# A fused eight-layer network: rope read from PSUM, a two-instruction Newton step, the first weights loaded first, and the absolute values of the five-bit jobs moved from ACT to DVE

## The chip, the cores and the metric

The kernel runs on all eight cores of one Trainium2 chip. Each core computes an eighth of the rows of the same network; the cores do not talk to each other. The metric is the device time of the slowest core, in microseconds (us). The time before the change is 865.62 us, the median of three runs (864.19 to 866.32).

The engines are called as the profile calls them: PE (TensorE, matrix products; PEld is its weight load), DVE (VectorE), ACT (ScalarE), POOL (GpSimd) and SP (SyncE, which here only issues loads). SBUF is the on-chip memory, PSUM the small memory that PE writes its products to.

## The reference, cut to what matters

64 sequences of 10 tokens with 512 features go through four layers. Each has an attention and a feed-forward part, and the feed-forward part of the first layer has an attention of its own: five attention blocks (L0a, L0f, L1, L2, L3). Each core holds 8 sequences, so 80 rows.

```python
h = tok(x)                                        # 128 -> 512
h = h + L0_attn(layernorm(h))                     # rope, 32 heads of 64, causal
h = h + L0_ffn(layernorm(h))                      # its own attention (16 heads of 128, normed q and k) and 8 experts
h = h + L1_attn(layernorm(h)); h = h + L1_ffn(layernorm(h))
h = h + L2_attn(layernorm(h)); h = h + L2_ffn(layernorm(h))
h = h + L3_attn(layernorm(h)); h = h + L3_ffn(layernorm(h))

def rope(x, cos, sin):                            # in every attention, on q and k
    return x * cos + rotate_half(x) * sin

def mse_quant_dequant(w):                         # L1_ffn: both 512 x 2048 weights, groups of 64
    base = max(amax(|w|), 1e-8) / 15
    for s in linspace(0.4, 1.0, 16):              # 16 candidate scales
        deq = clip(round(w / (base*s)), -15, 15) * base*s
        err = sum((deq - w)**2) per group; keep the scale with the least err
    return deq with the best scale
# L2_ffn: both weights rounded to three values (ternary) by the mean |w| of each group of 64
```

The weights of L1_ffn and L2_ffn are therefore quantised inside the kernel, on every core.

## The kernel before

Two threads of work are merged on each engine. The first, `steps`, is the network itself on the 80 rows: a norm, projections, rope, scores, softmax, mixing, output projection, and so on, layer by layer. It depends on itself from end to end. The second, `quant`, prepares weights: eight five-bit jobs of 128x2048 weights, then twelve ternary jobs of the same size. They need nothing of the first thread, but L1_ffn needs the five-bit weights and L2_ffn the ternary ones.

**What sets the order.** `ORDER` holds one list of numbers per engine (PE, ACT, DVE). They are run lengths: so many slices of `steps`, then so many of `quant`, and so on (function `in_turns`). Each engine takes its instructions strictly in that order, so an instruction that waits holds up all that stand behind it on its engine. SP issues the loads of the weight slabs of the first thread in order, into a ring of five buffers. ACT issues most loads of the second thread (`w_nat`) and all stores.

**A five-bit job.** `Amax` (DVE, L1303 to L1309) takes the largest magnitude of each group and the reciprocal. `Magnitudes` (ACT, L1325) writes the absolute value of all 128x2048 weights into `w_ratio`. `Scaled` (DVE, L1337) divides it by the group's scale. Then come 16 candidates. For each, `Place` (ACT, L1373) writes a rounded 8-bit value, one instruction over 2048 columns; `Differ` (PE, L1398 to L1408) forms the difference in two PSUM halves; `Squared` (ACT, L1426) squares the two halves into `w_err`; `Sum` (DVE, L1445) sums them per group into `errs`. After the 16, `Choose` and `Dequant` (DVE, L1460 to L1493) pick the scale and write the weights back, and `TurnHalf` transposes them on PE, copied by ACT (L1519).

**Rows and rope.** `Rows` multiplies a slab with the normed, transposed rows `xT` on PE into one of two row banks in PSUM (`row_banks`, in turn; L521). ACT copies the bank to a buffer `rows` (L529), and the bank is then free for the next but one projection. `Heads` (DVE) multiplies `rows` by cos (L580) and by sin (L590) and adds the two (L606, or L601 and L604 in L0f). In L0f ACT also squares the bank (L533) for the norm of each head, and DVE multiplies `rows` by a weight first (L576). There are 18 such projections: five in each of L0a and L0f, two in L1, three in each of L2 and L3.

**The root.** `rsqrt` (L371 to L378, DVE) starts from a bit trick and does three Newton steps of three dependent instructions each. It stands in every norm (14 times, on one value per row) and in the head norms of L0f (5 times, on four values per row).

**The start.** SP issues the first four small loads, then the first block of weights (job 0), then the constants, then the slabs. All engines wait for the first four loads. ACT's first instruction is the absolute value of job 0.

## Time and profile before

| | |
|---|---|
| runs | 865.62 us (median of 3) |
| profiled execution | 865.78 us |
| its span, first to last instruction, slowest core | 864.0 us |
| spans of the eight cores | 857.2 to 864.0 us |
| DVE busy | 694.8 us (80%), 953 instructions |
| PE busy | 671.3 us (78%), 2947 instructions |
| ACT busy | 625.0 us (72%), 630 instructions |
| POOL busy | 18.8 us (2%) |
| DMA | 108.53 MB, mean 126 GB/s |

The span is measured on the slowest core from its first to its last instruction; what lies around it is 1.8 us. A group of instructions shows its busy time, the mean length of one in ns, and how long its engine sat idle just before them and for whom. A row of busy time by stretch has, in this order: the stretch, its length, busy us (and instructions) of PE, PEld, DVE, ACT and POOL, the granted clock of TensorE as a share of full speed, the DMA share, and GB/s. Lengths of ACT's instructions overlap a little with their neighbours', so that their sum is above the engine's busy time. The first thread reaches the layers at these times, read at the first moments of each norm: L0a 9 us, L0f 173, its experts 367, L1 521, L1_ffn 592, L2 635, L2_ffn 706, L3 770, L3_ffn 823. The second thread is in its five-bit jobs from 13 to 588 us, and its ternary ones run to about 750.

### The profile page before, as it was taken

How to read it: one execution, taken by the hardware profiler on the slowest of the kernel's cores; microseconds unless marked ns; L12 is line 12 of the kernel's file. 1: busy time of each engine (PE TensorE's matmuls, PEld its weight loads, DVE VectorE, ACT ScalarE, POOL GpSimd, SP SyncE). 2: the span in 40 equal slices, each digit the busy share in tenths (PEclk: the TensorE clock that was granted, in tenths of full speed). 3: DMA queues.
4: the chain of work that ended last, by engine and by line, in shares of the span. 5: the costliest groups of instructions: out<-in, count | busy, mean ns of one | idle time of the engine just before them, and what ended most of it. 6: DMA issues, size and time to landing. Idle time of an engine off the chain costs nothing.

```text
span 864.0 us, 8531 instructions; the slowest of 8 cores (857.2 to 864.0 us)
## 1 busy us (share of the span) xinstructions
PE 671.3 (78%) x2947; PEld 307.4 (36%) x2947; DVE 694.8 (80%) x953; ACT 625.0 (72%) x630; POOL 18.8 (2%) x37
## 2 busy tenths in 40 slices
PE   3996768878756677988999997868965779657678
PEld 1332423323312233333444433343434534324333
DVE  4599997899999999799788779886979989763232
ACT  3899989899989999989999989944655454101101
POOL 6100000000000000000000000000000000000000
PEclk9999998999998999999999999967987588798589
DMA  7951001635230030363565633345986357244054
GB/s 213 318 153 42 2 1 53 196 93 179 72 82 1 1 97 4 98 173 95 143 205 162 180 140 110 98 134 190 255 234 187 110 161 157 67 146 149 3 166 151
DMA packets 41322, 108.53 MB, mean 126 GB/s; under 512 B 12048, under 2 KB 21056, under 8 KB 35520
## 3 DMA queue, kind: packets, MB, share of 16 engines
q1 hardware_dynamic: 16704, 78.63, 30.5%
q10 hardware_dynamic: 24576, 29.36, 11.2%
q8 instruction: 24, 0.39, 0.2%
q14 instruction: 18, 0.15, 0.1%
HBM read 96.28 MB, written 11.70 MB: 125 GB/s over the span
## 4 chain that ended last, share of the span: by engine, by line
DVE 37%; PE 33%; ACT 17%; issue 10%; DMA 2%; SPq 1%; ACTq 1%; DVEq 0%
DVE errs L1445 11%; ACT w_err L1426 9%; PE bank L887 5%; PE bank L1033 5%; PE bank L1159 4%; PE half L1401 4%; PE half L1408 4%; ACT w_int L1373 3%; PE bank L521 2%; PE half L1033 2%; DVE compact L716 2%; PE bank L819 1%; DVE w_nat L1493 1%; DVE masked L712 1%; DVE w_int L1488 1%
## 5 line engine op out<-in xcount | busy, mean ns | idle before, releaser
L1445 DVE TENSOR_REDUCE errs<-w_err 128x32 f32<-128x2048 f32 x128 | 287.9, 2280 | 51.1 <-ACT w_err L1426 50.5
L1426 ACT ACTIVATE w_err<-half 128x1024 f32<-128x1024 f32 x256 | 256.7, 1089 | 24.7 <-PE half L1408 9.4
L1373 ACT ACTIVATE w_int<-w_ratio 128x2048 uint8<-128x2048 f32 x128 | 253.3, 1980 | 4.4 <-DVE w_ratio L1337 4.4
L1401 PE MATMUL half<-w_int,w_err 128*128 128x512 fp8e4 x480 | 150.3, 396 | 77.9 <-ACT w_err L1426 77.6
L1408 PE MATMUL half<-w_int,w_err 128*128 128x512 fp8e4 x512 | 158.6, 393 | 0.0
L1401 PEld LDWEIGHTS half<-w_int,w_err 128*128 128x128 bf16 x480 | 34.1, 99 | 178.0 <-ACT w_err L1426 160.3
L1408 PEld LDWEIGHTS half<-w_int,w_err 128*128 128x128 bf16 x512 | 51.5, 101 | 70.0 <-issue 16.5
L521 PE MATMUL bank<-slab,xT 128*80 128x512 f32 (+4 forms) x152 | 61.3, 539 | 8.4 <-ACT xT L484 4.9
L1033 PE MATMUL bank<-slab,xT 128*80 128x352 f32 (+1 forms) x184 | 64.8, 494 | 1.0 <-ACT xT L484 1.0
L887 PE MATMUL bank<-slab,oT 128*80 128x512 f32 x104 | 56.0, 679 | 1.0 <-ACT oT L826 1.0
L1159 PE MATMUL bank<-slab,hidT 128*80 128x512 f32 (+1 forms) x104 | 48.5, 593 | 0.0
L1033 PEld LDWEIGHTS bank<-slab,xT 128*80 128x80 f32 x184 | 28.2, 156 | 28.6 <-issue 8.2
L1398 PE MATMUL half<-w_ratio,c_ident 128*128 128x512 f32 x64 | 32.4, 631 | 3.8 <-ACT w_nat L1519 2.9
L521 PEld LDWEIGHTS bank<-slab,xT 128*80 128x80 f32 x152 | 23.2, 163 | 32.5 <-issue 22.6
L484 ACT COPY xT<-bank 128x320 f32<-128x320 f32 x9 | 3.9, 431 | 36.7 <-PE bank L475 33.7
L475 PE MATMUL bank<-c_ident,normed_row 80*128 80x80 f32 x36 | 5.3, 281 | 29.4 <-DVE normed_row L449 15.2
L789 PE MATMUL bank<-c_ident,full 80*80 80x80 f32 x88 | 11.8, 283 | 21.0 <-DVE masked L712 12.4
L887 PEld LDWEIGHTS bank<-slab,oT 128*80 128x80 f32 x104 | 17.4, 172 | 28.4 <-issue 24.2
L1566 ACT COPY w_err<-half 128x1024 bf16<-128x1024 bf16 x12 | 12.1, 1011 | 19.7 <-PE half L1560 19.2
L819 PE MATMUL bank<-fullT,vbuf 80*64 80x80 f32 (+2 forms) x224 | 23.2, 303 | 2.2 <-ACT oT L826 2.2
L819 PEld LDWEIGHTS bank<-fullT,vbuf 80*64 80x64 f32 (+2 forms) x224 | 20.3, 170 | 5.7 <-issue 5.2
L1159 PEld LDWEIGHTS bank<-slab,hidT 128*80 128x80 f32 (+1 forms) x104 | 14.5, 150 | 17.9 <-issue 16.2
(235 smaller groups left out, 898.4 us busy)
## 6 DMA issues: line engine op xcount, KB each, us to landing
w_nat<-in_n_L_gu ACTq DMA_DIRECT2D x8, 1024.0 KB, 8.0
slab<-in_moe_d SPq DMA_DIRECT2D x8, 768.0 KB, 5.3
slab<-in_moe_g SPq DMA_DIRECT2D x8, 704.0 KB, 5.0
slab<-in_moe_u SPq DMA_DIRECT2D x8, 704.0 KB, 5.0
slab<-in_L_wo SPq DMA_DIRECT2D x5, 1024.0 KB, 6.8
slab<-in_L0a_wq SPq DMA_DIRECT2D x4, 1024.0 KB, 16.6
slab<-in_L0a_wo SPq DMA_DIRECT2D x4, 1024.0 KB, 5.6
slab<-in_L0f_wq SPq DMA_DIRECT2D x4, 1024.0 KB, 5.9
```

What stands on the lines that cost most here:

```text
L521: i = e.matmul(self.bank[0:T, c:c + n], src[0:kn, k, :], w[0:kn, k, :], start=(k == 0), stop=(k == len(kw) - 1))
L716: e.tensor_reduce(self.c[:, 4 * n:4 * n + 4, :], masked[n][:, :, :].rearrange("p h (s j) -> p h j s", j=SEQ), AX, ALU.add).then_inc(in_ord ...
L819: i = e.matmul(mix_bank.ap[p:p + dp, c * T:(c + 1) * T], vbuf[:, v * dp:(v + 1) * dp], self.turn.g[:, j, :], start=True, stop=True)
L887: i = e.matmul(self.bank[0:T, :], oT[:, self.at + c, :], self.slab.by_depth(D)[:, c, :], start=(self.at + c == 0), stop=(self.last and c = ...
L1033: i = e.matmul(o, x[:, k, :], rhs, start=(k == 0 and x is xs[0]), stop=(k == KC - 1 and x is xs[-1]))
L1159: i = e.matmul(acc_bank.ap[0:T, :], x[0:n, j, :], w[0:n, j, :], start=(self.first and j == 0 and x is xs[0]), stop=(self.last and j == len ...
L1373: e.activation(c.r, c.job.v, ACT.Relu, bias=QMAX, scale=-1.0 / c.n).then_inc(q_placed.sem, 1)
L1398: e.matmul(bank, ident[:, :], c.job.v[:, part], start=True, stop=False)
L1401: e.matmul(bank, minus, c.before.r[:, part].bitcast(F8), start=False, stop=True, skip_group_check=True)
L1408: i = e.matmul(bank, plus, c.r[:, part].bitcast(F8), start=False, stop=True, skip_group_check=c.k > 0)
L1426: e.activation(c.d[:, half * HALF:(half + 1) * HALF], halves[half][:, :], ACT.Square, bias=-QMAX * c.n).then_inc(q_sq.sem, 1)
L1445: e.tensor_reduce(c.job.errs[:, c.k, :], by_group(c.d), AX, ALU.add).then_inc(q_read.sem, 1)
```

## The change

- `Heads` reads the projected rows from the PSUM bank instead of from ACT's copy; ACT's copy goes, except in L1, where the rows are rotated in place. In L0f the product with the weight reads the bank and writes `rows`. The bank is free when DVE has read it.
- `rsqrt` on one value per row keeps -x/2 and does t = y * y * (-x/2) in one instruction whose two scalars are read from memory; a Newton step has two instructions.
- The first block of weights is loaded by ACT before anything else and no longer by SP behind the first four loads; DVE's `Amax` of job 0 stands ahead of the first norm.
- `Magnitudes` is a mask of the sign bit on DVE.
- The wait for the constants (`constants`) stands ahead of the first rope, not behind the first norm.
- All three lists of `ORDER` are new.

```diff
 ORDER = {
     "pe": [
-        8, 9, 2, 4, 4, 4, 4, 4, 2, 4, 5, 4, 3, 4, 4, 7, 2, 3, 8, 5, 3, 5, 3, 4, 4, 4, 3, 8, 4, 8, 3, 5, 3, 5, 5, 4,
+        8, 9, 4, 4, 2, 4, 6, 4, 5, 4, 2, 4, 4, 4, 2, 5, 6, 5, 2, 5, 4, 5, 3, 4, 4, 4, 3, 8, 4, 8, 3, 5, 3, 5, 3, 4,
...
@@ rsqrt
+            one = list(x.shape)[-1] == 1
+            minus_half = newton[:, 0, 1:2]
...
+            if one:
+                e.tensor_scalar(minus_half, x, -0.5, None, ALU.mult).then_inc(in_order.sem, 1)
...
             for _ in range(3):
-                e.tensor_tensor(t, x, y, ALU.mult).then_inc(in_order.sem, 1)
-                e.wait_ge(*in_order.mark())
-                e.scalar_tensor_tensor(out=t, in0=t, scalar=-0.5, in1=y, op0=ALU.mult, op1=ALU.mult).then_inc(in_order.sem, 1)
-                e.wait_ge(*in_order.mark())
+                if one:
+                    e.tensor_scalar(t, y, y, minus_half, ALU.mult, ALU.mult).then_inc(in_order.sem, 1)
+                    e.wait_ge(*in_order.mark())
+                else:
...
                 e.scalar_tensor_tensor(out=y, in0=t, scalar=1.5, in1=y, op0=ALU.add, op1=ALU.mult).then_inc(in_order.sem, 1)
...
@@ Rows
-                bank.free = self.squared if square else self.copied
+                bank.free = self.copied
...
@@ Heads
-                tmp.free = rows_step.row.free = self.roped
-                out_.free = self.roped
+                tmp.free = out_.free = self.roped
+                if rows_step.row:
+                    rows_step.row.free = self.roped
+                if not rows_step.copied:
+                    rows_step.bank_buffer.free = self.weighted or self.roped
...
             def view(self):
-                return self.rows.row.ap[:, self.c0:self.c0 + self.nh * self.a["d"]]
+                src = self.rows.row.ap if self.rows.row else self.rows.bank[0:T, :]
+                return src[:, self.c0:self.c0 + self.nh * self.a["d"]]
...
-                e.wait_ge(*self.rows.copied)
+                e.wait_ge(*(self.rows.copied or self.rows.done))
...
-                return Rows([(src, depth, slab.by_depth(c), 0, c)], [slab], [ready], square=head_weight is not None)
+                return Rows([(src, depth, slab.by_depth(c), 0, c)], [slab], [ready], square=head_weight is not None, copied=False)
...
@@ Magnitudes
-            def act(self, e):
+            def dve(self, e):
...
-                e.activation(self.job.v, self.job.w, ACT.Abs).then_inc(q_abs.sem, 1)
+                e.tensor_scalar(self.job.v.bitcast(I32), self.job.w.bitcast(I32), 0x7FFFFFFF, None, ALU.bitwise_and
+                                ).then_inc(q_abs.sem, 1)
...
@@ Start
-            act = pe
+            def act(self, e):
+                jobs[0].start_load(e)
+                self.pe(e)
...
@@ block.sync
-            others.pop(0).start_load(sp)
```

Where the instructions move, at three places. The lists below are the order of one engine's instructions, with the line of the kernel that issues each, what it writes and what it reads.

DVE at the start of the program, before (`gstat` are the maxima of job 0, `h` and `normed_row` the first norm, `w_ratio` the scaled magnitudes):

```order
L1822 TENSOR_TENSOR h<-bank,w_ratio 80x512
L417 BN_STATS stats<-h 80x6
L419 BN_AGGR mv<-stats 80x2
...
L449 TENSOR_SCALAR normed_row<-h,mv,newton 80x512
L1303 TENSOR_REDUCE gstat<-w_nat 128x32
L1305 TENSOR_SCALAR gstat<-gstat 128x32
L1307 RECIPROCAL gstat<-gstat 128x32
L1309 TENSOR_SCALAR gstat<-gstat 128x32
L1337 TENSOR_TENSOR w_ratio<-w_ratio,gstat 128x2048
```

and in the changed kernel:

```order
L1329 TENSOR_REDUCE gstat<-w_nat 128x32
L1331 TENSOR_SCALAR gstat<-gstat 128x32
L1333 RECIPROCAL gstat<-gstat 128x32
L1335 TENSOR_SCALAR gstat<-gstat 128x32
L1851 TENSOR_TENSOR h<-bank,w_ratio 80x512
L427 BN_STATS stats<-h 80x6
...
L459 TENSOR_SCALAR normed_row<-h,mv,newton 80x512
L1351 TENSOR_SCALAR w_ratio<-w_nat 128x2048
L1364 TENSOR_TENSOR w_ratio<-w_ratio,gstat 128x2048
```

The maxima moved ahead of the norm, and the mask (L1351) stands between the norm and the scaling.

PE at the start, before (L521 is the first projection, L1398 and L1408 the first candidate):

```order
L1818 MATMUL bank<-w_ratio,xT 80x512
L475 MATMUL bank<-c_ident,normed_row 128x80 x4
L521 MATMUL bank<-slab,xT 80x512 x2
L1398 MATMUL half<-w_ratio,c_ident 128x512 x2
L1408 MATMUL half<-w_int,w_err 128x512 x2
```

and in the changed kernel:

```order
L1847 MATMUL bank<-w_ratio,xT 80x512
L485 MATMUL bank<-c_ident,normed_row 128x80 x4
L536 MATMUL bank<-slab,xT 80x512 x3
L1425 MATMUL half<-w_ratio,c_ident 128x512 x2
L1435 MATMUL half<-w_int,w_err 128x512 x2
```

Three matmuls of the projection instead of two now stand ahead of the first candidate. (On ACT the first instructions were the table load, the absolute value and the copy to `xT`; now they are the load of job 0, the table load behind the wait for the transposes, and the copy.)

ACT in the L0a projections, before (L1373 and L1426 are the candidates, L529 the row copies, L633 the copies of turned heads):

```order
L1373 ACTIVATE w_int<-w_ratio 128x2048
L529 COPY rows<-bank 80x512
L1426 ACTIVATE w_err<-half 128x1024 x2
L1373 ACTIVATE w_int<-w_ratio 128x2048
L1426 ACTIVATE w_err<-half 128x1024 x2
L529 COPY rows<-bank 80x512
L1373 ACTIVATE w_int<-w_ratio 128x2048
L1325 ACTIVATE w_ratio<-w_nat 128x2048
L1426 ACTIVATE w_err<-half 128x1024 x2
L633 COPY qT<-bank 128x320
```

and in the changed kernel:

```order
L1400 ACTIVATE w_int<-w_ratio 128x2048
L1453 ACTIVATE w_err<-half 128x1024 x2
L1400 ACTIVATE w_int<-w_ratio 128x2048
L1453 ACTIVATE w_err<-half 128x1024 x2
L1400 ACTIVATE w_int<-w_ratio 128x2048
L657 COPY qT<-bank 128x320
L1453 ACTIVATE w_err<-half 128x1024 x2
```

The row copies and the absolute value of job 1 are gone from between the candidates.

## Rows read from the trace of the kernel before

**Rows 1.** Busy time (x instructions) of each engine by stretch, then clock, DMA.

```profile
27.00:96.00 69.00, 57.40 (x259) 23.28 (x260) 61.45 (x66) 68.12 (x66) 0.00 (x0) 1.00 0.41 136
96.00:160.00 64.00, 50.09 (x258) 22.40 (x256) 55.68 (x46) 59.37 (x60) 0.00 (x0) 0.92 0.14 42
160.00:241.00 81.00, 67.09 (x237) 25.02 (x236) 76.35 (x123) 74.70 (x70) 0.00 (x0) 0.98 0.42 127
241.00:308.00 67.00, 40.90 (x184) 16.86 (x182) 65.24 (x74) 61.75 (x57) 0.00 (x0) 0.95 0.13 39
308.00:374.00 66.00, 55.19 (x233) 23.71 (x231) 58.81 (x63) 63.56 (x61) 0.00 (x0) 0.97 0.24 70
374.00:438.00 64.00, 56.13 (x233) 24.61 (x232) 56.56 (x54) 61.48 (x61) 0.00 (x0) 1.00 0.48 137
438.00:505.00 67.00, 65.46 (x255) 28.76 (x254) 54.82 (x40) 65.33 (x66) 0.00 (x0) 1.00 0.57 172
505.00:582.00 77.00, 59.42 (x277) 27.31 (x275) 67.98 (x104) 63.71 (x67) 0.00 (x0) 0.89 0.36 120
582.00:770.00 188.00, 141.22 (x750) 78.21 (x750) 154.98 (x277) 87.54 (x94) 0.20 (x1) 0.80 0.58 166
```

**Rows 2.** The chain of waits of 27 to 96, then 241 to 308 us.

```profile
by line: ACT w_err L1426 28.5%; issue 18.1%; ACT w_int L1373 12.1%; DVE errs L1445 9.7%; PE bank L521 6.2%; PE half L1401 4.1%; PE half L1408 3.8%; DVE compact L716 3.6%; ACT w_ratio L1325 2.6%; DVE masked L712 2.4%; ACT rows L529 2.3%; ACT
by line: DVE errs L1445 48.6%; issue 7.7%; DVE w_nat L1493 3.4%; DVE w_int L1488 3.3%; DVE gstat L1303 3.3%; DVE w_ratio L1337 3.3%; DVE compact L716 3.2%; DVE row_out L601 2.1%; DVE masked L712 2.1%; DVE row_tmp L580 2.1%; DVE rows L576 1.
```

**Rows 3.** Groups of instructions: count, busy us, mean ns, idle before and releaser.

```profile
L1445 DVE TENSOR_REDUCE errs<-w_err 128x32 f32<-128x2048 f32 x128 | 287.9, 2280 | 51.1 <-ACT w_err L1426 50.5
L1325 ACT ACTIVATE w_ratio<-w_nat 128x2048 f32<-128x2048 f32 x8 | 15.8, 1979 | 0.0
```

**Rows 4.** DVE operations by group; from the third on, ns min/median/max.

```profile
L1337 DVE TENSOR_TENSOR w_ratio<-w_ratio,gstat 128x2048 f32<-128x2048 f32 x8 | 18.3, 2286 | 1.4 <-ACT w_ratio L1325 1.3
L1618 DVE TENSOR_SCALAR w_err<-w_err 128x2048 uint16<-128x2048 uint16 x6 | 4.1, 690 | 0.1
L606 DVE TENSOR_TENSOR row_out<-row_out,row_tmp x8: 421/686/689, 34.3 to 793.9; 80x512 f32<-80x512 f32 x7, 80x256 f32<-80x256 f32 x1
L894 DVE TENSOR_TENSOR h<-bank,h x4: 680/684/687, 172.7 to 822.1; 80x512 f32<-80x512 f32 x4
L449 DVE TENSOR_SCALAR normed_row<-h,mv,newton x5: 541/542/543, 12.3 to 825.9; 80x512 f32<-80x512 f32 x5
L449 DVE TENSOR_SCALAR low_q<-low_q,mv,newton x1: 409/409/409, 540.1 to 540.1; 80x256 f32<-80x256 f32 x1
L371 DVE TENSOR_SCALAR newton<-newton x14: 149/149/151, 10.3 to 824.0; 80x1 int32<-80x1 int32 x14
L433 DVE SCALAR_TENSOR_TENSOR newton<-mv x3: 215/216/216, 178.0 to 774.3; 80x1 f32<-80x1 f32 x3
```

**Rows 5.** ACT's row copies, ns min/median/max, first and last start.

```profile
L529 ACT COPY rows<-bank x18: 263/620/733, 30.6 to 792.0; 80x512 f32<-80x512 f32 x14, 80x256 f32<-80x256 f32 x3, 80x128 f32<-80x128 f32 x1
```

**Rows 6.** Instructions of the start in order of time: start us, length us.

```profile
2.56 0.43 SPq L1262 DMA_DIRECT2D w_nat<-in_n_L_pr  x1
8.39 0.69 DVE L1822 TENSOR_TENSOR h<-bank,w_ratio 80x512 f32<-80x512 f32 x1 [1.83 <-PE bank L1818]
10.05 1.28 ACT L1325 ACT_TABLE_LOAD   x1 [10.05 <-DMA w_nat<-in_n_L_pr]
13.68 0.43 ACT L484 COPY xT<-bank 128x320 f32<-128x320 f32 x1 [0.42 <-PE bank L475]
17.14 3.67 PE L521 MATMUL bank<-slab,xT 128*80 128x512 f32 x4 [3.50 <-DMA slab<-in_L0a_wk]
18.50 3.71 ACT L1373 ACTIVATE w_int<-w_ratio 128x2048 uint8<-128x2048 f32 x2 [4.40 <-DVE w_ratio L1337]
23.97 1.02 ACT L1426 ACTIVATE w_err<-half 128x1024 f32<-128x1024 f32 x1 [1.75 <-PE half L1408]
28.07 1.88 PE L521 MATMUL bank<-slab,xT 128*80 128x512 f32 x4
```

43 lines of the change are left out of this document (30 added, 13 removed), and 30 rows, old and new, of the table ORDER.

## The prediction

> **What bounds the kernel now.** I read the page's busy shares first: DVE 80% of the span, PE 78%, ACT 72%, as the table above has them. Such averages hide stages, so the second view is the busy time by stretch, cut where each five-bit job ends [rows 1]. From 27 to 582 us the kernel searches scales for eight blocks of weights, 16 candidates each, and both ACT and DVE are nearly full. Idle time there (stretch less busy) is, for ACT and DVE in turn: 0.9 and 7.5 us (27 to 96), 4.6 and 8.3, 6.3 and 4.6, 5.2 and 1.8 (241 to 308), 2.4 and 7.2, 2.5 and 7.4, 1.7 and 12.2, 13.3 and 9.0. The reader is to see the bound change hands: ACT in the first two stretches, DVE in the third and fourth (the L0f attention, heavy on DVE), ACT with PE beside it in the next three. The third view, the chain of waits of two stretches, says the same: 27 to 96 runs over ACT's squares and placings, 241 to 308 over DVE's error sums with no step of ACT among the large ones [rows 2]. From 582 to 770 us ACT is busy 88 of 188 us and DVE 155; so the search is where ACT's time counts.
>
> In sum DVE waits 50.5 us for ACT's squares over the whole search [rows 3]. That is the wait the change can shorten. DVE, on the other side, gets new work.
>
> **The absolute values.** ACT takes 1.98 us for each of eight [rows 3]. The first ran in a gap at the start, right after the table load at 10.05 [rows 6], so seven count, 13.9 us. DVE gets eight masks over 128x2048 words with one tensor source and an immediate. No row shows that form at four bytes. The normalised rows are a tensor-scalar operation on f32: 542 ns at 512 columns and 409 at 256, so 0.52 ns a column, where a tensor-tensor operation has 2286 ns at 2048 and 687 at 512, 1.04 a column [rows 4]. An int32 operation of one column takes 149 ns. So 149 + 2048 x 0.52 = 1.21 us, if a mask runs at the rate of an f32 multiply; the dear end is 2.28, the rate of a tensor-tensor operation, and the cheap end 0.69, what the mask of 2048 two-byte words takes [rows 4]. I take 1.2, since the two-byte mask shows that a bitwise operation isn't kept at one column per cycle.
>
> The Trainium skill (VectorE: DVE Perf Modes, "Mode 2×_2P") says that a four-byte operation with a single source in SBUF reads through both ports and so gives two results per cycle, while two tensors get one; the two slopes of [rows 4] agree with it, 0.52 and 1.04 ns.
>
> **The row copies.** 16 of the 18 copies of projected rows from PSUM go (those of L1 stay, their rows are rotated in place). Five are in the first stretch, 0.58 to 0.73 us each, 3.3 us; five in the L0f part, where ACT isn't the bound, which I credit with nothing; six in L2 and L3 [rows 5]. In their place DVE reads PSUM itself, in as many operations as before. An operation with a PSUM source took 684 ns at 512 columns, one from SBUF 686 [rows 4], so I charge nothing. In L3 the last copy stands on a path where nothing else runs, and its length is saved, 0.6 us by the median of the copies [rows 5]. In L2 DVE has other work, and I take 0.5. Together -1.1.
>
> The Trainium skill speaks against this edit: VectorE: DVE Perf Modes ("The TRN2 errata") gives a PSUM source 120 cycles of fixed cost and an SBUF source 58. By that rule each of 27 operations that now read PSUM would be an estimated 65 ns longer, 1.7 us over the kernel; by the rows, 684 and 686 ns, nothing is added.
>
> **The Newton step.** A single-column operation takes 0.15 us [rows 4], and with the gap to the next I count 0.19. Three of them make a step, and there are 14 roots of that form (the five with four columns stay as they are). Now two make a step, but one of them reads two scalars from memory. One such scalar costs 0.066 us more (216 ns against 150), two by that 0.28. A root was 0.19 + 9 x 0.19 = 1.90; now 0.19 + 0.16 for the added multiply + 3 x (0.32 + 0.19) = 1.88. So nothing, where counting instructions gives eight for ten. Bounds: 0.4 us less if such a scalar costs nothing, 0.1 more if it costs 0.1; seven roots stand on the path after 582 us: -2.8 to +0.7 [rows 4].
>
> **The start.** Before, the first weights are issued at 2.56 and there at 10.05. DVE begins the first norm at 8.39, and the first placing starts at 18.50, behind norm, group maxima and scaling: 10.1 us of DVE [rows 6]. Now ACT issues that load first, and DVE takes the maxima ahead of the norm. If the load takes its 7.5 us from about 0.7, it is there at 8.2, the mask adds 1.2, and the placing starts at 8.2 + 10.1 + 1.2 = 19.5. PE has more to lose. The maxima are one reduction like an error sum, 2.3, and three small operations, 0.9; so the norm begins at 11.4, 3.0 later, and with it xT, whose copy began at 13.68. ACT's table load of 1.28 us, which used to follow the wait for the weights, now stands behind the transposes. So xT is there at 13.7 + 0.4 + 3.0 + 1.3 = 18.4, after the slab, on which PE's first row matmul began at 17.14. PE then runs three row matmuls instead of two ahead of the first candidate; two took 3.67 there, a third is 1.8 more. Together 3.1 later. Against that, PE works at half rate here (four pieces of the same matmul take 3.67 at 17.14 and 1.88 at 28.07), and part of the first candidate's matmuls will now fall behind the point where it speeds up: 0.9 back, half of what these two rows differ by. So the first square starts 2.2 after 23.97. If the weights land with the first loads at 6.4, the norm is only 1.2 later and it is +0.9; with nothing back +3.1. I take +2.2.
>
> **The sum of the search.** By stretch, in us: 27 to 96, ACT loses 2.0 + 3.3; DVE (61.5 + 1.2) then is close behind, so -4.5. 96 to 160: -1.9. 160 to 241 and 241 to 308, DVE is the bound and gets a mask each: +1.2, +1.2. 308 to 374, the chain goes half over DVE: -0.7. 374 to 438: -1.9. 438 to 505, PE busy 65.5 of 67: -0.6. 505 to 582 has no absolute value: 0. That is -7.2. The new merge starts the L0f attention after 28 sums instead of 33 and spreads its five projections over sums 33 to 64 instead of 38 to 54. So DVE's steps go where DVE idled 8.3 and 7.2 us. ACT's 11.5 us of idle time in the two DVE stretches are what this can reach; I take 2 of them.
>
> -7.2 - 2.0 (merge) - 1.1 (L2, L3) + 2.2 (start) = -8.1. The profiled execution took 865.8 (span 864.0 and 1.8 around it), so 857.7. The median of the runs is 0.2 lower, which changes nothing.
>
> **The rivals.** *Better balance.* The sums' wait of 50.5 us shrinks by nearly all that ACT gives up (13.9 + 6.6) and DVE pays 8.5: 555 us of search become 543, with the start and L2, L3 some -11, and up to 4 more where the merge runs ternary jobs ahead: 851. For it: ACT is idle 37 us in the search, DVE 58, all of it waits for each other. Against it: in the two DVE stretches nothing that ACT gives up comes back, and each gets a mask more.
>
> *The mask at one column per cycle.* 2.3 instead of 1.2 us on DVE: 1.1 more at the start and in the two DVE stretches: 861.
>
> *ACT's time is not worth its length.* PE, the third of the loop, takes over in the late stretches, as its 97 to 98% in 438 to 505 suggest. Then -3.2 goes, and the merge's 2: 863.
>
> *Banks held by DVE* (slower). A row bank was free when ACT had copied it; now it is held until the rope, or the product with the norm's weights, has passed DVE's queue. PE takes its instructions in order, so a projection whose bank is still held stops the candidates behind it. Gaps by the order: in L0a PE reaches the bank three candidates behind the sum that the rope follows, at the fourth query group of L0f two. Two leaves no slack. If six projections each wait for one sum, 2.3 us, that is +13.8: 871.5. From 1.4 us each the gain is eaten up, and the kernel is slower. Against it: one candidate is 3.9 us long, and most gaps are three.
>
> **Chances.** Forecast 0.45 (alone 853 to 862); better balance 0.22; mask at half rate 0.08; ACT's time not worth it 0.15; banks held 0.10. No difference is what lies within 0.3%, 2.6 us, about what a measurement of this kernel can tell: 863.0 to 868.2. Faster takes the forecast but for 0.03, the balance, most of the half-rate case and a third of the fourth: 0.75. Same 0.13, slower 0.12. The range leaves out the held banks and the best of the balance: 848 to 865.
>
> **What would show it.** Right: mask at 1.2 us; ACT's busy time down by 25 us over the span and DVE's up by 9; the error sums' wait for ACT well under 50; a root of 1.9 us still; the first square near 26; the gain complete by the end of the search but for one us. Wrong: a mask of 2.3; PE waiting at the rows' line for a rope; sums that wait as long as before; the tail after the last sum different by more than 3 us, for which I have no step.

## The result, and the profile after

The kernel after takes 856.0 us (median of six runs), the kernel before 866.0 beside it; the ratio is 0.987, with a 95% interval of 0.984 to 0.991. The profiled execution took 855.96 us with a span of 854.2 on the slowest core. The forecast was 857.7. In two of these six runs, and in one of the six beside them, a whole die was some per cent slower; such runs are left out of the ratios and of every number and count below, and without them the two medians are 855.6 and 865.6. The table shows that the total came out of errors of opposite sign. It gives, as means over the eight cores, the times between the starts of single instructions (the first square; the last job's choice of scale; the second moments in front of L3's attention and of its feed-forward part; the last addition to `h`), and the same on core 1, the slowest in both executions.

| us | before, mean | after, mean | core 1: before, after | difference |
|---|---|---|---|---|
| first square starts | 23.9 | 27.4 | 24.0, 27.9 | +3.9 |
| from there to the last choice (the search) | 554.0 | 532.9 | 554.8, 533.9 | -20.9 |
| from there to L3 | 191.8 | 195.4 | 194.5, 195.8 | +1.3 |
| L3's attention | 49.4 | 48.0 | 49.6, 48.7 | -0.9 |
| L3's feed-forward, to the last addition | 37.9 | 40.9 | 37.9, 44.7 | +6.8 |

The times are read to a tenth, so a difference can be 0.1 off. The forecast for the same parts was +2.2 for the start, -9.2 for the search and -1.1 for all behind it. On core 1 they came out as +3.9, -20.9 and +7.2: the search gained 11.7 us more than forecast, and the rest gave 10.0 of them back.

First the page of after: the busy times, the chain that ended last (the third line is the same for the kernel before), and the group rows that answer to [rows 3].

```profile
PE 670.3 (78%) x2947; PEld 310.6 (36%) x2947; DVE 702.4 (82%) x933; ACT 605.6 (71%) x606; POOL 20.0 (2%) x37
DVE 51%; PE 32%; ACT 8%; issue 7%; DMA 1%; SPq 0%; DVEq 0%; ACTq 0%
DVE 37%; PE 33%; ACT 17%; issue 10%; DMA 2%; SPq 1%; ACTq 1%; DVEq 0%
L1472 DVE TENSOR_REDUCE errs<-w_err 128x32 f32<-128x2048 f32 x128 | 287.9, 2279 | 35.5 <-ACT w_err L1453 34.7
L1351 DVE TENSOR_SCALAR w_ratio<-w_nat 128x2048 int32<-128x2048 int32 x8 | 9.8, 1220 | 0.1
```

DVE is the bound to a larger part now: 51% of the chain, where before it had 37%; ACT's share fell from 17% to 8%. DVE's wait for ACT's squares fell from 50.5 to 34.7 us. The mask takes 1.22 us.

The second view is the busy time by stretch on core 1, cut at the eight choices, with the same columns as [rows 1].

```profile
28.00:98.00 70.00, 61.22 (x288) 25.48 (x286) 62.34 (x67) 68.00 (x65) 3.47 (x7) 1.00 0.40 143
98.00:163.00 65.00, 52.68 (x257) 24.02 (x258) 63.23 (x72) 58.57 (x58) 0.00 (x0) 0.97 0.22 70
163.00:230.00 67.00, 51.42 (x190) 18.98 (x189) 65.07 (x79) 62.88 (x56) 0.00 (x0) 1.00 0.31 96
230.00:297.00 67.00, 42.08 (x176) 16.10 (x173) 65.45 (x71) 62.87 (x56) 0.00 (x0) 1.00 0.20 62
297.00:368.00 71.00, 59.37 (x266) 27.68 (x264) 66.18 (x83) 64.56 (x64) 0.00 (x0) 0.95 0.23 71
368.00:430.00 62.00, 56.52 (x236) 26.30 (x236) 57.32 (x55) 59.64 (x60) 0.00 (x0) 1.00 0.47 145
430.00:496.00 66.00, 61.64 (x241) 26.01 (x240) 56.02 (x41) 63.55 (x63) 0.00 (x0) 1.00 0.50 160
496.00:562.00 66.00, 57.10 (x240) 24.95 (x238) 56.92 (x73) 62.12 (x63) 0.00 (x0) 0.95 0.31 112
```

The third job took 81 us before, with 123 DVE instructions in it [rows 1]; now it takes 67 with 79. The network's work that stood there went to its neighbours: job 2 has 63.2 us of DVE work instead of 55.7, job 5 has 66.2 instead of 58.8. Over the whole search, from the first square (24 us before, 28 after) to the last choice (579 and 562), DVE's idle time (the stretches less its busy time) is 41 us, where it was 61, and ACT's busy time is down from 519 to 502.

The chain of waits of the first and the fourth job, to be held against [rows 2]:

```profile
by line: DVE errs L1472 28.7%; issue 11.4%; ACT w_err L1453 8.7%; DVE compact L740 5.3%; PE bank L687 4.9%; PE half L1435 3.7%; DVE masked L736 3.5%; PE half L1428 3.3%; DVE w_ratio L1364 3.3%; DVE gstat L1329 3.1%; ACT w_int L1400 3.0%; DV
by line: DVE errs L1472 41.8%; issue 12.5%; DVE w_nat L1520 3.4%; DVE w_int L1515 3.3%; DVE gstat L1329 3.3%; DVE w_ratio L1364 3.3%; DVE row_out L625 3.1%; DVE row_out L628 3.1%; DVE row_tmp L604 3.1%; DVE gstat L1487 3.0%; DVE rows L599 2
```

In the first job the chain ran over ACT's squares (28.5%) and placings (12.1%); now it runs over DVE's sums. The fourth was DVE's and still is.

The single operations, to be held against [rows 4, 5] (ns min/median/max, first and last start; the third row reads the bank, the fourth the copied rows; the sixth is who waited for the fifth, us and times):

```profile
L376 DVE TENSOR_SCALAR newton<-newton x14: 139/140/141, 15.9 to 807.5; 80x1 f32<-80x1 f32 x14
L381 DVE TENSOR_SCALAR newton<-newton x42: 268/269/270, 16.0 to 808.7; 80x1 f32<-80x1 f32 x42
L604 DVE TENSOR_TENSOR row_tmp<-bank,c_cos_L0a x5: 674/681/687, 33.3 to 69.1; 80x512 f32<-80x512 f32 x5
L604 DVE TENSOR_TENSOR row_tmp<-rows,c_cos_L0f x5: 686/687/689, 178.4 to 293.8; 80x512 f32<-80x512 f32 x5
L599 DVE TENSOR_TENSOR rows<-bank,vecs x5: 676/676/687, 177.7 to 293.1; 80x512 f32<-80x512 f32 x5
  PE bank L536: 2.1, 2
L545 ACT COPY rows<-bank x2: 607/625/643, 546.6 to 554.7; 80x512 f32<-80x512 f32 x2
```

A PSUM source costs DVE nothing here: 681 ns from the bank, 687 from SBUF. The operation with two scalars from memory takes 269 ns. PE waited for a bank that DVE held only twice, 2.1 us together. Two row copies of 18 are left.

The start, in order of time (start us, length us), against [rows 6]:

```profile
0.75 0.41 ACTq L1288 DMA_DIRECT2D w_nat<-in_n_L_pr  x1
10.60 0.23 DVE L1726 CAST ident<-c_ident 128x128 bf16<-128x128 f32 x1 [10.60 <-DMA c_ident<-in_c_ident]
10.74 2.28 DVE L1329 TENSOR_REDUCE gstat<-w_nat 128x32 f32<-128x2048 f32 x1
13.88 0.69 DVE L1851 TENSOR_TENSOR h<-bank,w_ratio 80x512 f32<-80x512 f32 x1
19.17 1.28 ACT L494 ACT_TABLE_LOAD   x1 [19.17 <-PE bank L485]
20.95 4.72 PE L536 MATMUL bank<-slab,xT 128*80 128x512 f32 x6 [1.86 <-ACT xT L494]
25.51 1.88 PE L1425 MATMUL half<-w_ratio,c_ident 128*128 128x512 f32 x4
27.85 1.02 ACT L1453 ACTIVATE w_err<-half 128x1024 f32<-128x1024 f32 x1 [2.28 <-PE half L1435]
```

The first four small loads are there at 10.60 us; in the kernel before DVE had already begun the addition to `h` that follows them at 8.39. With the big load in front of them they came later, and all engines wait for them. Then PE does three row matmuls (20.95 to 25.5) before the first candidate.

Last, the tail. The granted clock of TensorE over L3's feed-forward part, first on core 1, then on core 3 (columns as above; the clock is the third number from the end):

```profile
core 1 of [0, 1, 2, 3, 4, 5, 6, 7], span 854.2 us
818.00:830.00 12.00, 12.00 (x37) 5.93 (x36) 4.17 (x8) 1.41 (x4) 0.00 (x0) 0.81 0.75 246
830.00:842.00 12.00, 12.00 (x35) 5.30 (x34) 3.64 (x7) 1.33 (x5) 0.00 (x0) 0.81 0.53 185
core 3 of [0, 1, 2, 3, 4, 5, 6, 7], span 843.9 us
816.00:828.00 12.00, 12.00 (x44) 5.81 (x43) 4.38 (x9) 1.83 (x6) 0.00 (x0) 1.00 0.90 281
```

Core 3 has the full 2.4 GHz in its row; core 1 gets 0.81 of that, a value between the two levels of the rest of the kernel. In 12 us, with PE busy throughout, it does 37 and 35 matmuls where core 3 does 44, and its part of the layer is longer (44.7 us against 37.0). Cores 0, 1, 4 and 5 have it, cores 2, 3, 6 and 7 do not, and the spans show it:

```profile
core 0: 849.5 us, clock 0.913
core 1: 854.2 us, clock 0.908
core 2: 845.2 us, clock 0.918
core 3: 843.9 us, clock 0.922
core 4: 851.5 us, clock 0.905
core 5: 851.6 us, clock 0.911
core 6: 842.0 us, clock 0.920
core 7: 843.4 us, clock 0.924
```

So core 3 gained 15.6 us and core 1, which sets the time, 9.8.

### The profile page after: what moved, and what is told of

Its sections match the earlier page's. It is cut to its first block, busy times and chain, and to the rows that moved or that the text cites. A ratio compares the mean times of both kernels' runs of the same rounds, so it can differ in the third digit from the quotient of the medians.

```text
span 854.2 us, 8478 instructions; the slowest of 8 cores (842.0 to 854.2 us)
## 1 busy us (share of the span) xinstructions
PE 670.3 (78%) x2947; PEld 310.6 (36%) x2947; DVE 702.4 (82%) x933; ACT 605.6 (71%) x606; POOL 20.0 (2%) x37
## 3 DMA queue, kind: packets, MB, share of 16 engines
q1 hardware_dynamic: 16560, 77.58, 28.6%
## 4 chain that ended last, share of the span: by engine, by line
DVE 51%; PE 32%; ACT 8%; issue 7%; DMA 1%; SPq 0%; DVEq 0%; ACTq 0%
DVE errs L1472 17%; PE bank L1059 6%; ACT w_err L1453 4%; PE half L1428 4%; PE half L1435 4%; PE bank L911 4%; PE bank L1185 4%; PE bank L536 3%; DVE compact L740 2%; PE half L1059 2%; DVE w_nat L1520 2%; ACT w_int L1400 2%; DVE w_int L1515 2%; DVE masked L736 1%; PE bank L843 1%
## 5 line engine op out<-in xcount | busy, mean ns | idle before, releaser
L1472 DVE TENSOR_REDUCE errs<-w_err 128x32 f32<-128x2048 f32 x128 | 287.9, 2279 | 35.5 <-ACT w_err L1453 34.7
L1428 PE MATMUL half<-w_int,w_err 128*128 128x512 fp8e4 x480 | 146.6, 387 | 64.6 <-ACT w_err L1453 64.6
L1435 PE MATMUL half<-w_int,w_err 128*128 128x512 fp8e4 x512 | 155.6, 386 | 0.0
L1435 PEld LDWEIGHTS half<-w_int,w_err 128*128 128x128 bf16 x512 | 50.7, 99 | 67.5 <-issue 12.1
L1059 PE MATMUL bank<-slab,xT 128*80 128x352 f32 (+1 forms) x184 | 68.7, 514 | 2.6 <-DVE row_out L1109 1.5
L536 PE MATMUL bank<-slab,xT 128*80 128x512 f32 (+4 forms) x152 | 62.4, 547 | 5.0 <-ACT xT L494 2.9
L1185 PE MATMUL bank<-slab,hidT 128*80 128x512 f32 (+1 forms) x104 | 51.1, 617 | 0.0
L1541 PE MATMUL half<-c_ident,w_nat 128*128 128x128 f32 x128 | 17.5, 294 | 7.6 <-DVE w_nat L1520 5.8
L724 PE MATMUL bank<-kT,qT 64*80 64x80 f32 (+3 forms) x176 | 15.4, 269 | 10.2 <-DVE masked L736 9.6
```

The costliest lines, as they stand in the source:

```text
L536: i = e.matmul(self.bank[0:T, c:c + n], src[0:kn, k, :], w[0:kn, k, :], start=(k == 0), stop=(k == len(kw) - 1))
L1059: i = e.matmul(o, x[:, k, :], rhs, start=(k == 0 and x is xs[0]), stop=(k == KC - 1 and x is xs[-1]))
L1185: i = e.matmul(acc_bank.ap[0:T, :], x[0:n, j, :], w[0:n, j, :], start=(self.first and j == 0 and x is xs[0]), stop=(self.last and j == len ...
L1428: e.matmul(bank, minus, c.before.r[:, part].bitcast(F8), start=False, stop=True, skip_group_check=True)
L1435: i = e.matmul(bank, plus, c.r[:, part].bitcast(F8), start=False, stop=True, skip_group_check=c.k > 0)
L1472: e.tensor_reduce(c.job.errs[:, c.k, :], by_group(c.d), AX, ALU.add).then_inc(q_read.sem, 1)
```

## The experiments

In what follows "cut pair" means two neighbouring cores (0 and 1, 2 and 3, ...) whose mean span is over 5 us above that of the other pairs of the same kernel (in its other runs too). In each profiled execution that has one, the clock of 0.81 stands in the tail of just those cores.

**The absolute value back on ACT** (u_abs), the rest as after:

```diff
-            def dve(self, e):
+            def act(self, e):
-                e.tensor_scalar(self.job.v.bitcast(I32), self.job.w.bitcast(I32), 0x7FFFFFFF, None, ALU.bitwise_and
-                                ).then_inc(q_abs.sem, 1)
+                e.activation(self.job.v, self.job.w, ACT.Abs).then_inc(q_abs.sem, 1)
```

> The changed kernel with its new order, but the absolute values back on ACT. My theory (ACT's time in the search was the bound in five of eight stretches, and giving up the seven absolute values bought most of the gain): the last job's choice of scales starts 6 to 10 us later than the 561.8 of the changed kernel, its ACT busy time is 15 us higher, and DVE waits for ACT's squares well above 34.7 us. The rival (the new order made the gain, whatever engine takes the absolute value): last choice within 3 us of 561.8.

Measured: 855.0 us, ratio 0.989 [0.986, 0.993]. The search is 540.7 us instead of 532.9, the way from the first square to L3 7.6 us longer. ACT is busy 12.9 us more (618.5), and DVE waits 42.0 us for its squares. So my theory held, not the rival. But only one pair of 40 is cut, so the total is no longer than that of after. The mask is worth 7.6 us in this order, and the total hides it.

**The row copies back** (u_rope): rope reads `rows` in SBUF again, and so does L0f's product with the weight (the main line of the edit):

```diff
-                return Rows([...], [slab], [ready], square=head_weight is not None, copied=False)
+                return Rows([...], [slab], [ready], square=head_weight is not None)
```

> The changed kernel with its new order, but ACT copies the projected rows out of PSUM again and the rope reads the copies, as before. My theory: the five copies in the first stretch lie on ACT's path, the five of L0f partly; last choice 3 to 5 us after 561.8, the part from the L3 norm on 0.6 us longer. The rival (banks held until DVE's rope make PE wait, so that the copies were worth having): last choice earlier than 561.8.

Measured: 866.0 us, ratio 0.999 [0.996, 1.003]: in the total no gain is left. Part of that is the clock again: six of the nine runs have a cut pair, and the three others took 858.8 to 862.9. The search is 541.4, and all of its loss on core 1 is in the first job (79.0 us instead of 70.1). There DVE waits for two of the five copies (who waited for the line of the copies, us and times):

```profile
L545 ACT COPY rows<-bank x5: 576/629/709, 39.4 to 74.4; 80x512 f32<-80x512 f32 x5
  DVE row_tmp L602: 12.9, 2
  PE bank L536: 4.6, 2
```

Five copies are 3.2 us of ACT's time, but the wait for two of them is 12.9. A copy stands in ACT's queue behind placings and squares, so what it costs is the place and not the length; here the places are those of an order that was laid out without copies. L3's attention, too, takes 49.4 us on the six uncut cores of the profile (as before), where after has 47.2 on its four uncut ones.

**The three-instruction Newton step back** (u_newton):

```diff
-            one = list(x.shape)[-1] == 1
+            one = False
```

> The changed kernel with three instructions in each Newton step instead of two. By the rows a root took 1.90 us with three and takes 1.92 with two (0.269 us for the operation with two scalars from memory), so my theory is no difference: total and last choice within 1 us of the changed kernel's, DVE busy 0.9 us lower. The rival (fewer dependent instructions are faster): each of seven roots after the search 0.3 us longer, 2 us in all.

Measured: 851.0 and 851.6 us in two runs, 4.3 less than after, though every core has more to do. A root is 1.89 us, 0.16 longer; first square to L3 is 1.9 us longer, L3's feed-forward 38.8 us on all cores. No pair of 8 is cut. Two runs are few, and by themselves they settle nothing.

**The old start** (v_start): job 0's load with SP's others, the norm ahead of the maxima on DVE.

```diff
-                jobs[0].start_load(e)
                 self.pe(e)
+            others.pop(0).start_load(sp)
     "dve": [
-        0, 2, 10, 9, 1, 12, ...
+        3, 2, 7, 9, 1, 12, ...
```

> The changed kernel, but job 0 is loaded by SP as the fifth load again and DVE does the first norm ahead of job 0's maxima (the two first numbers of DVE's list). My theory: the early load took the DMA queues from the four small loads, which landed at 10.6 us instead of 6.3, and this is what moved the first square from 24.0 to 27.9. Here they land at 6.3, the norm starts at 8.4, the first square at 25 to 26, and the last choice is 2 to 3 us earlier than 561.8. The rival (PE's third row matmul and ACT's table load alone are the loss): first square still at 27 or later.

Measured: 852.6 us, ratio 0.985 [0.980, 0.990]. The first square starts at 24.9 instead of 27.4 and the end of the search comes 2.8 earlier, with three row matmuls ahead of the first candidate as in after. Two things go back here together, the load and DVE's order; the merge alone, next, parts them. Thirteen pairs of 16 are cut.

**The merge alone** (a_merge_only) and **the mask alone** (a_abs_only), each on the kernel before:

```diff
 ORDER = {
-    "pe": [ 8, 9, 2, 4, 4, ...     (all three tables of before)
+    "pe": [ 8, 9, 4, 4, 2, ...     (all three tables of after; for the mask alone the tables stay)
```

> The kernel before with the new merge (the table of positions) alone: ACT still does the absolute values and the row copies, job 0's load stays with SP's, the Newton step has three instructions. The search of before is 554 us, that of after 533; with ACT's absolute values put back it was 540.5, with the row copies put back 541. Theory A (the parts add up: 7.5 for the mask, 8 for rope from PSUM, so 5.5 for the merge): search 549, total 860 to 861. Theory B (the merge is worth something only with the ACT time that the other edits free): search 553 to 555, total 865. Theory C (the merge is most of the gain and each of the others gives its 7.5 only because the positions were found with it): search 545 or less, total under 857. A start of the first square near 24 for all.

> The kernel before with the absolute value as a mask on DVE alone, in the old merge. Theory A (what the mask takes off ACT is worth its length where ACT is the bound, as the sum had it without the row copies: 2.0 and 1.9 and 1.9, less 1.2 twice, and 1.3 for two late stretches): search 554 less 4 to 5, total 861 to 862. Theory B (the mask is worth 7.5 wherever it stands, as in the new merge): search 546.5, total 858. Theory C (in the old merge DVE has no room for it): search 553 to 556, total 865 to 867.

Measured: the merge alone is slower than before, 871.9 us, ratio 1.006 [1.002, 1.009]. Its first square starts at 28.6, 4.7 later than before, and the way from there to L3 is 747.8 us (before 745.8). Its start, with job 0's load in its old place:

```profile
10.40 2.29 DVE L1303 TENSOR_REDUCE gstat<-w_nat 128x32 f32<-128x2048 f32 x1 [3.30 <-DMA w_nat<-in_n_L_pr]
13.62 0.69 DVE L1822 TENSOR_TENSOR h<-bank,w_ratio 80x512 f32<-80x512 f32 x1
```

Here DVE waits for the weights and adds to `h` at 13.62; in after, with the early load, it waits for the small loads and does so at 13.88. So by these rows the maxima ahead of the norm put off the norm wherever the load stands, and the early load bought nothing back. The mask alone gives 862.1, ratio 0.994 [0.990, 0.997], 742.0 on that way. No theory of the merge held: its search is 550.5, 3.5 shorter than before, but what it gains there it gives back behind it. The mask came near theory A, with 3.5 us of the search instead of 4 to 5. By job, on core 1, from choice to choice (the first from the first square), in us (the forecast is that of all edits together; "merge, rope, no mask" is u_abs and "merge, mask, no rope" is u_rope, both with the early load and the short root):

| job | before | forecast | mask alone | merge alone | merge, rope, no mask | merge, mask, no rope | after |
|---|---|---|---|---|---|---|---|
| 1 | 72.0 | -4.5 | 72.3 | 77.2 | 70.0 | 79.0 | 70.1 |
| 2 | 63.9 | -1.9 | 61.1 | 65.2 | 64.7 | 65.2 | 65.2 |
| 3 | 81.1 | +1.2 | 82.2 | 66.5 | 65.4 | 66.4 | 66.4 |
| 4 | 67.2 | +1.2 | 68.4 | 71.5 | 70.2 | 66.9 | 66.9 |
| 5 | 65.6 | -0.7 | 64.4 | 71.5 | 73.0 | 70.7 | 71.1 |
| 6 | 64.3 | -1.9 | 62.7 | 64.2 | 64.2 | 62.4 | 62.5 |
| 7 | 66.6 | -0.6 | 64.9 | 67.1 | 67.2 | 65.3 | 65.4 |
| 8 | 74.1 | 0 | 75.5 | 68.5 | 65.2 | 65.1 | 66.3 |

For the mask alone the forecast's method holds in most jobs: +1.2 and +1.2 in the two DVE stretches came out as +1.1 and +1.2, and jobs 2, 5, 6 and 7 are within about 1 us. The first job was to give 2.0 without the copies and gave nothing, and the eighth is 1.4 longer. The merge is what it missed: the third job loses 14.6 us and the eighth 5.6, the first, fourth and fifth gain 5.2, 4.3 and 5.9. Rope from PSUM takes the first job's excess away, the mask the fourth's. Each edit frees what the new order presses on: on top of the merge's 550.5 us the search loses 9.1 by the mask (u_rope), 9.8 by rope from PSUM (u_abs) and 17.6 by both (in all three with the short root, whose part is 1.5 by u_newton), while in the old order the mask is worth 3.5. Rope from PSUM in the old order wasn't tried, so what it is worth there is not shown.

**A longer root, by one operation** (d_root): the two-instruction form stays, and each root gets one more single-column operation.

```diff
             e.wait_ge(in_order.sem, in_order.total)
+            if one:
+                e.tensor_scalar(minus_half, x, -0.5, None, ALU.mult).then_inc(in_order.sem, 1)
+                in_order.mark()
+                e.wait_ge(in_order.sem, in_order.total)
             for _ in range(3):
```

> The kernel after, with one more single-column operation (0.14 us and a gap, about 0.18) in each of the 14 roots: the two-instruction form is kept, but a root is as long as the three-instruction one again, 1.9 us. Theory A (the cut of TensorE's clock to 0.81 in the last layer depends on when the cores' TensorE starts there, and the two-instruction root is one thing that moves this start): the cut is rare or gone, as in the kernel with the three-instruction form, no pair of cores is 7 us behind the others, and the slowest core is at 849 in span, total 851 to 852, faster than after although each core has more to do. Theory B (the cut has nothing to do with the root's length; that the kernel with the three-instruction form lacked it was chance): most runs have two or three pairs with the cut, the slowest cores at 852 to 857 in span, total 857 to 858, that is after's 856.0 plus 7 roots of 0.18 on the path.

Measured: 851.4 us, ratio 0.983 [0.975, 0.991]; one pair of 16 cut. Theory A: with an instruction added to each of 14 roots the median is 4.2 us lower, although the way from the first square to L3 is 3.1 longer. The two intervals overlap; the count of cut pairs, one of 16 for nine of 16, is the plainer sign.

**Only the late roots, only the early ones** (d_late, d_early):

```diff
...
-            if one:
+            if longer:          # one, and the 8th to 14th root (d_late), the 1st to 7th (d_early)
```

> The kernel after with the extra single-column operation (0.18 us with its gap) only in the last 7 of the 14 roots, those that begin after the search, from 598 us on. With it in all 14 roots the slowest core was 4.6 us faster than after, since TensorE's clock was not cut to 0.81 in the last layer. Theory A (the cut is decided where it shows, by the way the last layer's roots space TensorE's work there): the cut is rare here too, search 533 as after, L3's feed-forward 38.8, spans 845 to 847, total 848 to 849. Theory B (the cut comes from what went before, the density of the search): the cut stays in about half the pairs of cores, total 856 to 857.

> The same operation in the first 7 roots alone, those at the start and inside the search (15.8 to 537 us). Theory A (decided in the last layer): the cut stays in half the pairs, as after, and the search is 2 us longer: total 858. Theory B (decided by the search): the cut is rare, total 850 to 851 with L3's feed-forward at 37 to 38.

Measured: with the late roots longer 849.4 us (0.978 [0.972, 0.985]) and no cut pair of 12; the clock of core 1 there, at the place where after had 0.81:

```profile
core 1 of [0, 1, 2, 3, 4, 5, 6, 7], span 845.1 us
815.00:827.00 12.00, 12.00 (x45) 6.11 (x44) 5.63 (x11) 1.82 (x6) 0.00 (x0) 1.00 0.86 275
827.00:842.00 15.00, 14.11 (x43) 5.65 (x41) 2.93 (x7) 1.32 (x5) 0.00 (x0) 1.00 0.36 123
```

With the early ones longer it is 857.3 (0.985 [0.977, 0.993]), the search 535.4, L3's feed-forward 37.0 on the six uncut cores, and two pairs of 12 are cut, each in another of its three runs. For the late roots that is theory A. For the early ones the total is that of theory A, but its half of the pairs didn't come; none of 12 against two of 12 is also too few to tell the two kernels apart by themselves.

**The old start with long roots** (v_newton): v_start and u_newton together.

> The kernel with the old start (job 0's load in its old place, norm ahead of maxima) and the three-instruction Newton form as well. Theory A (a longer root keeps the clock of the last layer at full speed): the 3.5 us of the start and the 5 of the cut are both gained, span of the slowest core 846, total 847 to 848. Theory B (the cut depends on how early the last layer comes, and this kernel is as early as the one with the old start, which had it in 13 of 16 pairs of cores): the cut stays, total 853 to 854, as with the two-instruction form plus about one us.

Measured: 848.7 us, ratio 0.981 [0.972, 0.989], one pair of 16 cut, where v_start with short roots had 13. L3 comes at 755 us in this kernel and at 753 in v_start, so the cut isn't bound to how early the last layer comes.

**The slabs ahead of the constants** (v_best): v_newton, with two row matmuls ahead of the first candidate and two slab loads moved up.

```diff
+            for s in slab_list[0:2]:
+                sp.dma_start(s.ap, s.src).then_inc(s.arrived[0], 16)
             for dst, src in const_loads:
     "pe": [
-        8, 9, 4, 4, ...
+        7, 9, 5, 4, ...
```

> The kernel with the old start and the three-instruction Newton form (848.7 us), with two row matmuls instead of three ahead of the first candidate on TensorE and the first two slabs of L0a issued ahead of the constants on SP. There TensorE waited until 17.74 us for the slab and began the first candidate at 22.77. Theory A (the start is bound by those rows): the slab lands 4 us earlier, the rows are out of the way before the first placing at 20.2, the first square starts at 23 instead of 25, total 846.5 to 847. Theory B (the constants that now land later hold up the first norm's neighbours or the L0a ropes, or the first candidate is bound by ACT's placing): no change, 848 to 849. If the clock of the last layer is cut to 0.81 in it more often, because it is 2 us earlier, 853 to 855.

Measured: 853.2 us, ratio 0.983 [0.977, 0.990]; the first square starts at 27.9 instead of 24.9. Two of its four runs have a cut pair and took 855 and 858, the others 851. Theory B had the late constants but expected no loss from them: on DVE the wait for the last constant stands in front of the mask, and the slabs made that constant late.

```profile
20.49 1.23 DVE L1351 TENSOR_SCALAR w_ratio<-w_nat 128x2048 int32<-128x2048 int32 x1 [3.66 <-DMA gate_w<-in_gate_w]
```

Its cut pair, cores 2 and 3 of the profile, has the full clock in L3's first busy stretch and 0.81 only from 803.5 us on (core 2; the clock is the third number from the end):

```profile
768.00:778.00 10.00, 8.18 (x28) 3.34 (x27) 3.94 (x6) 1.09 (x3) 0.00 (x0) 1.00 0.82 246
817.00:852.00 35.00, 32.22 (x88) 13.77 (x86) 9.18 (x17) 3.14 (x11) 0.00 (x0) 0.81 0.51 150
```

**What the runs point to** (v_final): the old start, two row matmuls, the loads in their order, short roots in the first seven, three-instruction ones in the last seven.

```diff
-            one = list(x.shape)[-1] == 1
+            number[0] += list(x.shape)[-1] == 1
+            one = list(x.shape)[-1] == 1 and number[0] <= 7
```

> After's mask, rope from PSUM and merge, with the old start (job 0's load with SP's, norm ahead of the maxima), two row matmuls instead of three ahead of the first candidate on TensorE, the two-instruction Newton step in the first 7 single-column roots (start and search) and the three-instruction one in the last 7. Theory A (the short root is worth its length in the search, 2 us between the kernel with all roots short and the one with none, and brings on the cut to 0.81 when it stands in the tail): search 532 to 533, L3's feed-forward 38.8, the cut in no more than one pair of cores in ten, first square 23 to 24, total 845 to 846.5. Theory B (what mattered with the operation added in the last 7 roots was its number, not the root's length; or the cut comes with an earlier last layer, which here would be the earliest of all): the cut in half the pairs, total 851 to 853. If only the two rows fail to help: first square 25, total 847.

Measured: 848.2 us (845.2 to 851.9, six runs), ratio 0.980 [0.976, 0.984]; after's was 0.987, and its interval [0.984, 0.991] only touches this one. The first square starts at 23.9, the search is 532.5. Three of its six runs have a cut pair and took 850 to 852, the other three 845.2 to 846.1. So theory A's time holds for half of the runs; its one pair in ten came out as one in eight (3 of 24).

The counts of cut pairs together (the late roots are the seven behind the search; short is 1.73 us, long about 1.9):

| kernel | late roots | first square to L3, us | cut pairs |
|---|---|---|---|
| after; v_start | short | 728.3; 728.0 | 9 of 16; 13 of 16 |
| d_early | short | 730.8 | 2 of 12 |
| u_abs; u_rope | short | 735.9; 737.7 | 1 of 40; 9 of 36 |
| d_late; v_final | long | 728.8; 728.7 | 0 of 12; 3 of 24 |
| u_newton; v_newton; d_root | long | 730.2; 730.3; 731.4 | 0 of 8; 1 of 16; 1 of 16 |
| v_best | long | 730.4 | 2 of 16 |
| a_abs_only; a_merge_only | long | 742.0; 747.8 | 1 of 40; 0 of 40 |
| before | long | 745.8 | 13 of 200 |

Among the kernels that need 728 to 732 us from the first square to L3, those with short late roots have 24 cut pairs of 44, those with long ones 7 of 92. The counts were taken in several sets of runs, and the kernel before, run beside each, had 1 of 68, 7 of 68, 4 of 28 and 1 of 36, so small differences say nothing. The largest stands within one set: v_start 13 of 16, u_rope 9 of 36, u_abs 1 of 40, u_newton 0 of 8, before 1 of 68. So a longer late root goes with fewer cuts, and a slower search may too. Which property of TensorE's work they change is not settled: u_rope, with short roots and a slower search, has 9 of 36, which neither explains. Nor is the longer root free: L3's feed-forward takes 38.8 us on uncut cores with it, 37.0 or 37.7 with the short one.

## Why the prediction came out, and where it was wrong

The forecast of 857.7 is 1.7 us above the result and the range holds it. That it came so near is luck: the search gained 11.7 us more than forecast, and the start, the way behind the search and the clock of the last layer took nearly all of that back on the slowest core.

- *The absolute values.* 1.21 us a mask forecast, 1.22 measured. Its worth by stretch held for most jobs in the old order. ACT's busy time was to fall by 25 us and fell by 19.4. The instructions that went are 25.0 us long together (15.8 of absolute values, 9.2 of copies), and all lengths on ACT added up fell by 31.5; but neighbouring instructions of ACT overlap, by 88 us in all before and 76 now, and the busy time counts an overlap once. DVE's was to rise by 9 and rose by 7.6.
- *The row copies.* "An operation with a PSUM source took 684 ns at 512 columns, one from SBUF 686 [rows 4], so I charge nothing" holds, with 681 and 687 ns. The Trainium skill (VectorE: DVE Perf Modes, "The TRN2 errata") has a higher fixed cost for a PSUM source; the trace shows none. What their removal brings was mis-sized: 3.3 us in the first stretch, 0.5 in L2 and 0.6 in L3. In the new order it is 8.9 us in the first job, since the step counted ACT's length and not DVE's wait behind ACT's queue (12.9 us for two copies), and 2.2 in L3's attention on uncut cores.
- *The Newton step.* The step "now 0.19 + 0.16 for the added multiply + 3 x (0.32 + 0.19) = 1.88" is off: a root is 1.73. The operation with two scalars takes 0.27, and the next one starts 0.03 behind it, not 0.19, so that a step is 0.49. Its first operation takes 0.07 before the next one starts, not 0.19. With the longer root the way from the first square to L3 was 1.9 (u_newton) and 3.1 us (d_root) longer, where the step had nothing.
- *The sum of the search.* This is where the prediction failed most: the search was to lose 9.2 us and lost 20.9. "I take 2 of them", for the merge, is not far from what the merge gives alone, 3.5. The term that was mis-sized is "That is -7.2", the mask and the copies, which it priced in the stretches of before and then added to the merge. That holds in the old order, where the mask gave 3.5. In the new order, which moves the network's work between stretches (the third job gives 14.7 us, the fifth takes 5.5), the mask is worth 7.8 us of search and rope from PSUM 8.5. The rival of the better balance named the mechanism, the wait of the sums for ACT (50.5 us before, 34.7 after), and with 12 us of search was nearer; even it was too small.
- *Behind the search.* The new order leaves work over: DVE is busy 169 us between the last choice and L3, where it was 160, and this way is 3.6 us longer on average. With the merge alone it is 5.5 longer. The prediction had no term for it.
- *The start.* "If the load takes its 7.5 us from about 0.7, it is there at 8.2" was off by 0.9 for the load itself (issued at 0.75, it took 8.3), and by more in what else it delays: the four small loads beside it came at 10.60, and DVE began the maxima only then, at 10.74 instead of 8.2. The first square starts at 27.9 and not at 26.2; +3.9 for +2.2. That ACT's table load would now lie on the path was right (19.17 to 20.45).
- *The tail.* As wrong the prediction named "the tail after the last sum different by more than 3 us, for which I have no step": so it was. Core 1's L3 feed-forward is 6.8 us longer, under the clock of 0.81, and its attention 1.5 longer than on an uncut core. With 47.2 and 37.4 us there, as on cores 2 and 3, it would end almost 9 us earlier, at 845.4 in span and 847 in all: the forecast would have been 10 us too high and its range left.
- *The rivals.* Banks held by DVE: PE waited 2.1 us in all, in L0f. The half-rate mask is out by its length. That ACT's time is not worth its length is refuted in the new order by u_abs and u_rope: with 12.9 us of ACT's work back the search is 7.8 longer, with the copies back 8.5. In the old order the mask gave 3.5 for the 13.9 that ACT gave up.

## What to carry to other kernels

Where work is merged by a table of positions, a table and the edits it was found with are one change: alone the table lost 6 us, most of it at the start, and with the edits it gained. The same mask was worth 3.5 us of search in one order and 7.8 in the other. Before adding up stretches ask what the new order puts into each, and whether the sum of work behind the last stretch grew. A copy in the queue of a busy engine costs the wait of whoever needs it. And compare the stages of all cores one by one, with their clocks, before a total is believed: a gain of 7.6 us (the mask) and one of 2 to 3 (the roots) were invisible in the total, since the slowest pair of cores lost as much in the last layer.

## What the runs showed of the hardware

TensorE was granted 0.81 of full speed, neither 1.2 nor 2.4 GHz, in pairs of cores of the same kernel at the same time. In after, v_start, u_rope and d_early it begins between 764 and 780 us, 3.5 to 9 us after the clock was back at full speed behind the pause of L3's first norm; in v_best only at 803.5, 5 us after the next stretch at half clock. From there to the end of the network it stands wherever the other cores have the full clock. It costs such a core 6 to 9 us of L3. The Trainium skill (TensorE: Matmul & The Clock Gate, "Seeing it yourself") has a peak-current limiter that takes a whole die to 13/16 of the clock once three of its cores run dense matmuls, for as long as the load lasts. The value agrees, 0.81. The extent doesn't: in the profile of after it was one pair of each die with the other at full clock, as in the spans above, and in that of v_start three pairs of four; and a search of 530 us with core 1 at 0.95 to 1.00 did not bring it on.

A load of 1 MB issued 0.01 us after the first of four small ones on another queue delayed the last of these by some 4 us (10.60, where v_start, which issues it behind them, has 6.47). A DVE operation on one column with two scalars from memory takes 269 ns where one with immediates takes 140 to 150.
